# One list of 71 expert slots, waits from registers, scaling on ScalarE and residual adds on GpSimd

## The chip, the cores and the metric

The kernel runs on one core of a Trainium2 chip. The metric is device time in microseconds (us): 387.41 us is the median of three executions before the change (387.14 to 388.51). One more execution was profiled; it took 388.14 us.

## What is computed

For 32 batches of 128 tokens with 128 features, a style-modulated projection gives keys, each token attends over its own 16 heads of 8 features, and a second modulated projection gives the router's input `z`. A mixture of eight experts follows, with two experts for each token, then a layer norm and a residual:

```python
logits = z @ Wr.T + br
topk_vals, topk_idx = jax.lax.top_k(logits, 2)
topk_w = jax.nn.softmax(topk_vals, axis=-1)
for e in range(8):
    cw = jnp.sum(topk_w * (topk_idx == e), axis=-1)
    y = gelu(z @ W1[e].T + b1[e]) @ W2[e].T + b2[e]      # 128 -> 512 -> 128
    out = out + cw[:, None] * y
v = out + z
result = x + layernorm(v) * ln_w + ln_b
```

## The kernel before

The order of the work is written out by hand, engine by engine, with semaphores between the engines. The 32 batches are eight chunks of four. For every chunk VectorE (DVE) forms the scores, the softmax and the weighted sums `av` (`scores`, `less_max`, `normalise`, `attend`, lines 534 to 570), TensorE (PE) projects and transposes, ScalarE (ACT) scales, and `choose`, `place`, `weigh` route the tokens.

A routed token's row is scattered by GpSimd (POOL, L331) into the DRAM buffer `xs`, which is sorted by expert and was filled with marked empty rows at the start (L209, `xs<-fill`). A tile of 128 such rows is the work of one **slot**: SyncE (SP) reads the slot's tile and expert from `slot_tab` into registers (`value_load`, L250 and L252) and starts two transfers, tokens into `xg` and weights into `w1b` (both recorded as L209); PE transposes (L724), multiplies up (L804) and down (L818), ACT does the gelu (L432) and weights the result into `yb` (L440), and POOL scatters `yb` into the DRAM buffer `yd` (L337), in the tokens' order. Each engine's program holds the slots at fixed places between the chunks' own work.

The slots form two groups. Chunks 0 to 6 share one list of 63 slots, chunk 7 has a list of 15, with an `xs` buffer each: 78 slots. A slot stands in the program where its tile is sure to be full, or, for the last slots of a group, where the group's last chunk is routed: chunk 6 releases slots 41 to 62, chunk 7 releases 63 to 77. On SP `load_slot(n)` runs for all slots in order, and from slot 70 on one `results_in(c)`, the load of chunk c's expert results from `yd` into `av`, stands behind each of the next seven slots. The first of them waits until all of group 0 has landed. On DVE `combine` runs once for each group: `total` (L653 to L660) for each of its chunks, `inverse_deviations` (L666 to L673) for all of them together, and `finish` for each:

```python
for j in range(J):                          # L680, four of 128x128
    last = V.tensor_scalar(out=res[:, c, j], in0=yg[:, c, j, 0], scalar1=y1[:, b], scalar2=nb[:, b], ...)
link(V.tensor_tensor(out=res[:, c], in0=res[:, c], in1=lnw..., op=ALU.mult))              # L683
V.tensor_tensor(out=res[:, c], in0=res[:, c], in1=xall[:, c * J:c * J + J], op=ALU.add)   # L686
```

POOL adds `ln_b` to the residual `xall` at the start (`shift_residual`, L312). SP stores each chunk (`store`) when its `finish` is done.

Of the kernel before, what the change touches and what calls it, by code (L numbers as in the profile page):

```python
# [19 lines left out]
def adaln_ffn(nc, x, xt, heads, small, w1s, w2t, norm, b2, out):  # L20
# [7 lines left out]

    f32, i32, u32, bf16 = mybir.dt.float32, mybir.dt.int32, mybir.dt.uint32, mybir.dt.bfloat16
# [12 lines left out]
    GROUPS = (7, 1)  # L42
    G = len(GROUPS)
    FIRST = [sum(GROUPS[:g]) for g in range(G)]
    CAP = [n * J for n in GROUPS]
    KS = [TOP * J * n + E - 1 for n in GROUPS]
    SLOT0 = [sum(KS[:g]) for g in range(G)]
    K = sum(KS)
    OFFSET = E * (E - 1) // 2
    W = F + 2  # L50
    NX, NB, NY = 10, 5, 4
# [5 lines left out]
    NOWHERE = 1.0  # L57

    def group_of(c):

        g = max(g for g in range(G) if FIRST[g] <= c)
        return g, c - FIRST[g]

    def known(c):

        g, a = group_of(c)
        return SLOT0[g] + (KS[g] if a == GROUPS[g] - 1 else TOP * J * (a + 1) - E + 1)

    release = [min(c for c in range(C) if n < known(c)) for n in range(K)]

    def home(n):

        c = release[n]
        g, a = group_of(c)
        return n - SLOT0[g] - TOP * J * a + E - 1, c

    slot_at, q = {}, 0
    for n in range(K):
        q = max(q, (release[n] + 2) * PLACES + START)
        slot_at[q] = n  # L80
        q += 1
    LAST = q

    xs = [nc.dram_tensor(f"xs{g}", ((E * CAP[g] + E - 1) * 128, W), f32, kind="Internal").ap() for g in range(G)]
# [3 lines left out]
    with ExitStack() as ctx:  # L88
# [6 lines left out]
        def sem(name):  # L95
# [22 lines left out]
        xTall = sb("xTall", [F, B, N])  # L118
# [4 lines left out]
        kk = sb("kk", [128, 2, J, 2, F])  # L123
        prod = sb("prod", [128, J, R, F])
        SF = sb("SF", [128, J, 2, H, H])
        prob = sb("prob", [128, 2, J, H, H])
# [10 lines left out]
        region = sb("region", [128, G, E])  # L137
        base = sb("base", [128, 2, E])
        ended = sb("ended", [128, E], i32)
        full = sb("full", [128, C + G, E], i32)  # L140
        first = sb("first", [128, C + G, E])
# [6 lines left out]
        slotno = sb("slotno", [128, C, 2])  # L148
        slot_tab = sb("slot_tab", [128, C, 2], i32)
# [10 lines left out]

        spare = kT[:, :, :].rearrange("p j n -> p (j n)")
# [4 lines left out]
        res = prod[:, :, :, :].rearrange("p j r f -> p (j r f)")[:, 0:C * J * F].rearrange(  # L166
            "p (c j f) -> p c j f", c=C, j=J)
# [9 lines left out]
        def tiles(p):  # L177
            return p[:, :].rearrange("p (j n) -> p j n", j=J)

        names = ["heads_in", "small_in", "norm_in", "b2_in", "b2_kept", "b2_placed", "w2_in", "fill_set", "one_set",  # L180
# [5 lines left out]
                 "x_in", "x_shifted", "fin_ready", "out_done", "dve_chain"]  # L186
        s = {n: sem(n) for n in names}
        xT_in = [sem(f"xT_in{n}") for n in range(2)]
        filled = [sem(f"filled{g}") for g in range(G)]
        scattered = [sem(f"scattered{c}") for c in range(C)]  # L190
        xg_in = [sem(f"xg_in{n}") for n in range(NX)]
        w1b_in = [sem(f"w1b_in{n}") for n in range(NB)]
# [3 lines left out]
        def fills(g):  # L196

            return -(-(E * CAP[g] + E - 1) // FILL)

        def group_landed(engine, g):  # L200

            for u in range(NY):
                engine.wait_ge(y_out[u], 16 * len([n for n in range(SLOT0[g] + KS[g]) if n % NY == u]))

        with nc.Block() as block:
            @block.sync
            def _(sp):
# [7 lines left out]
                load(xTall[:, J:C * J], xt[:, J:C * J], xT_in[1])  # L215
                load(w2T[:, :, :, :], w2t, s["w2_in"])
                load(xall[:, :, :], x, s["x_in"])
# [3 lines left out]
                for g in range(G):  # L221
                    whole = xs[g].rearrange("(p r) f -> p (r f)", p=128)
                    end = (E * CAP[g] + E - 1) * W
                    for n in range(0, end, FILL * W):
                        m = min(FILL * W, end - n)
                        load(whole[:, n:n + m], rows[:, 0:m], filled[g])
# [4 lines left out]

                def results_in(c):

                    g, a = group_of(c)
# [7 lines left out]
                def load_slot(n):  # L242

                    p, c = home(n)
                    g, a = group_of(c)
                    sp.wait_ge(s["slots_ready"], c + 1)
                    sp.wait_ge(scattered[c], 16 * TOP * J)
                    if n >= NX:
                        sp.wait_ge(y_out[(n - NX) % NY], 16 * ((n - NX) // NY + 1))
                    tile = sp.value_load(slot_tab[p:p + 1, c, 1:2], min_val=0, max_val=E * CAP[g] + E - 2)  # L250
                    load(xg[:, n % NX], xs[g][bass.ds(tile * 128, 128), :], xg_in[n % NX])
                    expert = sp.value_load(slot_tab[p:p + 1, c, 0:1], min_val=0, max_val=E - 1)  # L252
                    if n >= NB:
                        sp.wait_ge(s["h_ready"], n - NB + 1)
                    load(w1b[:, n % NB], w1s[bass.ds(expert * F, F), :], w1b_in[n % NB])
# [10 lines left out]
                for c in range(FIRST[-1], C):  # L266
                    results_in(c)
# [635 lines left out]
```

## Time and profile before

| what | us |
|---|---|
| median of three executions | 387.41 |
| the profiled execution | 388.14 |
| its span, first to last instruction | 386.4 |
| DVE busy | 276.5 |
| PE busy | 277.4 |
| ACT busy | 219.4 |
| POOL busy | 190.0 |

The 1.74 us between the profiled execution and its span lie outside the instructions. PE at 72% and DVE at 72% of the span look alike, but they are busy at different times: DVE works almost without a pause while the chunks are computed, then rests while the last slots run, and works again to the end, when PE rests. The shares over the span therefore say little, and the stretches have to be read one by one. SP appears in the views as SPq, with the moments at which it issues a transfer.

### The profile page before, as it was taken

What the parts mean: (1) busy time and instruction counts of PE and PEld (TensorE: products, weight loads), DVE (VectorE), ACT (ScalarE), POOL (GpSimd) and SP (SyncE); (2) the same over time, 40 slices, a digit from 0 to 9 for tenths busy, and PEclk for the clock granted to TensorE, in tenths of its full rate; (3) what the DMA queues carried; (4) which work ended last, traced back from release to release, by engine and by line L of the source; (5) the groups of instructions that cost most, each with busy time, mean ns of one, the idle gap of its engine ahead of it and who ended that gap; (6) DMA issues with size and microseconds to landing.
All of it is one profiled execution on the core that took longest, in us unless ns stands there. A gap on an engine that the chain in (4) does not pass through costs nothing.

```text
span 386.4 us, 8021 instructions
## 1 busy us (share of the span) xinstructions
PE 277.4 (72%) x2148; PEld 247.2 (64%) x2148; DVE 276.5 (72%) x513; ACT 219.4 (57%) x659; POOL 190.0 (49%) x186
## 2 busy tenths in 40 slices
PE   4124834756758988988988996998899988888200
PEld 2004724635638986976977985997888877778100
DVE  3779999999999989989988998913000000289996
ACT  3341441444468699589689679566666665656100
POOL 6074006508408737856855874875774444424300
PEclk9999965966959999999999999999999999989755
DMA  7999996111156165246426416616676656795141
GB/s 261 412 412 413 413 406 256 35 34 37 40 138 165 39 160 141 68 108 164 110 85 167 122 58 165 159 50 171 177 204 161 162 139 158 223 316 196 57 166 54
DMA packets 33812, 65.70 MB, mean 170 GB/s; under 512 B 5751, under 2 KB 16333, under 8 KB 33387
## 3 DMA queue, kind: packets, MB, share of 16 engines
q1 hardware_dynamic: 29083, 56.47, 46.9%
q0 software_dynamic: 4544, 8.47, 6.4%
q8 instruction: 20, 0.33, 0.4%
q10 hardware_dynamic: 144, 0.26, 0.2%
q14 instruction: 21, 0.17, 0.2%
HBM read 36.64 MB, written 29.45 MB: 171 GB/s over the span
## 4 chain that ended last, share of the span: by engine, by line
DVE 34%; PE 30%; ACT 13%; issue 10%; SPq 6%; DMA 5%; POOL 2%; ACTq 0%; POOLq 0%
PE pH L804 11%; DVE av L570 8%; PE pY L818 7%; DVE prod L534 5%; ACT h L432 4%; DVE SF L536 4%; PE pO L751 4%; PE pZ L751 4%; SPq L209 3%; DVE prod L680 2%; DMA xg<-xs 2%; DVE prod L683 1%; SPq L250 1%; DVE prob L561 1%; ACT prob L400 1%
## 5 line engine op out<-in xcount | busy, mean ns | idle before, releaser
L337 POOL DMA_INDIRECT yd<-yb,xg x78 | 92.9, 1191 | 86.2 <-ACT yb L440 61.3
L331 POOL DMA_INDIRECT xs<-zrow,row_x x64 | 79.3, 1238 | 70.8 <-DMA xs<-fill 26.5
L432 ACT ACTIVATE h<-pH,w1b 128x128 f32<-128x128 f32 x312 | 89.6, 376 | 39.9 <-PE pH L804 37.5
L804 PE MATMUL pH<-xgT,w1b 128*128 128x128 f32 x624 | 88.5, 286 | 12.2 <-issue 4.4
L804 PEld LDWEIGHTS pH<-xgT,w1b 128*128 128x128 f32 x624 | 78.2, 197 | 21.5 <-issue 17.4
L818 PE MATMUL pY<-w2T,h 128*128 x624 | 84.8, 280 | 7.2 <-ACT yb L440 4.3
L818 PEld LDWEIGHTS pY<-w2T,h 128*128 128x128 f32 x624 | 77.4, 195 | 9.5 <-issue 9.5
L570 DVE TENSOR_TENSOR av<-prob,kk 128x2048 f32<-128x2048 f32 x32 | 72.1, 2314 | 0.3
L653 DVE TENSOR_TENSOR av<-av 128x512 f32<-128x512 f32 x8 | 5.4, 678 | 69.5 <-DMA av<-yd 69.5
L751 PE MATMUL pO<-ident,av 128*128 128x128 f32 x256 | 35.3, 298 | 9.4 <-DVE av L570 9.4
L534 DVE TENSOR_TENSOR prod<-pX,kk 128x4608 f32<-128x4608 f32 x8 | 39.6, 4949 | 2.8 <-ACT kk L386 2.8
L536 DVE TENSOR_REDUCE SF<-prod 128x576 f32<-128x4608 f32 x8 | 39.6, 4954 | 0.3
L751 PEld LDWEIGHTS pO<-ident,av 128*128 128x128 f32 x256 | 32.6, 156 | 10.4 <-issue 5.7
L440 ACT ACTIVATE yb<-pY,xg 128x128 f32<-128x128 f32 x78 | 30.3, 388 | 5.8 <-PE pY L820 5.8
L751 PE MATMUL pZ<-ident,av 128*128 128x128 f32 x256 | 32.1, 281 | 0.0
L751 PEld LDWEIGHTS pZ<-ident,av 128*128 128x128 f32 x256 | 29.8, 146 | 0.1
L724 PE MATMUL pG<-ident,xg 128*128 128x128 f32 x78 | 23.0, 295 | 9.0 <-DMA xg<-xs 5.8
L425 ACT COPY xgT<-pG 128x128 f32<-128x128 f32 x78 | 21.6, 277 | 3.9 <-PE pG L724 3.9
L405 ACT ACTIVATE oT<-pO,style 128x128 f32<-128x128 f32 x16 | 5.9, 367 | 30.8 <-PE pO L751 30.8
L724 PEld LDWEIGHTS pG<-ident,xg 128*128 128x128 f32 x78 | 11.2, 144 | 16.3 <-issue 8.2
L734 PE MATMUL pX<-xT,small_sb 128*128 128x512 f32 x16 | 12.8, 894 | 11.4 <-DVE SF L536 11.2
L312 POOL TENSOR_TENSOR xall<-xall,norm_sb 128x512 f32<-128x512 f32 x8 | 11.8, 1514 | 14.5 <-DMA xall<-in_x_dram 14.5
(125 smaller groups left out, 322.2 us busy)
## 6 DMA issues: line engine op xcount, KB each, us to landing
w1b<-in_w1s_dram SPq DMA_DIRECT2D x78, 258.0 KB, 2.8
xs<-fill SPq DMA_DIRECT2D x22, 780.0 KB, 21.2
xg<-xs SPq DMA_DIRECT2D x78, 65.0 KB, 2.3
av<-yd SPq DMA_DIRECT2D x8, 512.0 KB, 4.8
w2T<-in_w2t_dram SPq DMA_DIRECT2D x1, 2048.0 KB, 12.2
xall<-in_x_dram SPq DMA_DIRECT2D x1, 2048.0 KB, 17.3
out_dram<-prod SPq DMA_DIRECT2D x8, 256.0 KB, 2.0
xTall<-in_xt_dram SPq DMA_DIRECT2D x1, 1792.0 KB, 7.7
```

Source lines behind the costliest of these rows:

```text
L331: GP.indirect_dma_start(xs[g], index, zrow[:, c * J + j, t, :], None).then_inc(scattered[c], 16)
L337: GP.indirect_dma_start(yd, index, yb[:, n % NY, :], None, bounds_check=C * 128 * J * TOP - 1, oob_is_err=False).then_inc(y_out[n % NY], 16)
L425: A.copy(xgT[:, n % 2], pxg).then_inc(s["xgT_ready"], 1)
L432: last = A.activation(h[:, n % 2, q], pH[n % 2][:, 128 * q:128 * q + 128], ACT.Gelu, bias=w1b[:, n % NB, FF + q:FF + q + 1])
L440: A.activation(yb[:, n % NY], py, ACT.Copy, scale=xg[:, n % NX, F + 1:F + 2]).then_inc(s["y_ready"], 1)
L534: link(V.tensor_tensor(out=prod[:, :, :, :], in0=tiles(pX).unsqueeze(2).broadcast_to([128, J, R, F]), in1=window(c % 2, 0, J, R), op=ALU.m ...
L536: V.tensor_reduce(out=SF[:, :, 0, :, 0:R].rearrange("p j h s -> p j s h"), in_=prod[:, :, :, :].rearrange("p j r (h d) -> p j r h d", d=D) ...
L570: V.tensor_tensor(out=av[:, j].rearrange("p s (h d) -> p s h d", d=D), in0=p, in1=v, op=ALU.mult).then_inc(s["av_ready"], 1)
L724: return PE.transpose(dst, src, ident[0:n, 0:n])
L751: last = PE.matmul(tiles(pOZ[j % 2])[:, j], av[:, j, d], ident[:, :], start=d == 0, stop=d == H - 1, is_transpose=True)
L804: last = PE.matmul(pH[u][:, 128 * q:128 * q + 128], w1b[:, w, 128 * q:128 * q + 128], xgT[:, u], start=True, stop=True)
L818: PE.matmul(py, h[:, u, q], w[:, bass.ds(expert * (Q * F) + q * F, F)], start=q == 0, stop=False)
```

## The change

- The two groups become one list of 71 slots in one `xs` buffer. Chunk 6 now releases slots 41 to 48, chunk 7 releases 49 to 70, in two lists: full tiles and each expert's first unfinished one (57 slots in all up to there), then the rest.
- There are 24 `xg` buffers (10 before) and 7 `w1b` buffers (5 before), and 15 slots of chunk 7 put their weights into `pair` and `prod`, which attention has left by then. The results go to `av` instead of `prod`.
- All `results_in` stand behind all `load_slot`. Each reads four counts from the table `landed`, which DVE works out (`count_needed`), and waits for these.
- `shift_residual` moves from POOL's start to DVE, behind `count_needed`. `combine` takes the eight chunks in two halves; all eight `finish` come at the end. ACT does the scaling that was L680, behind its last slot. DVE multiplies by `ln_w`, and the residual is added by DVE for even chunks and by POOL for odd ones.
- At the start the fill of `xs` precedes the loads of `w2T` and `xall`; `xT` comes chunk by chunk, six of the loads issued by ACT.

The diff, cut to its core:

```diff
-    GROUPS = (7, 1)
-    KS = [TOP * J * n + E - 1 for n in GROUPS]
+    K = TOP * J * C + E - 1
-    NX, NB, NY = 10, 5, 4
+    NX, NB, NY = 24, 7, 4
...
                 def results_in(c):
-                    g, a = group_of(c)
                     if c == 0:
                         sp.wait_ge(s["o_ps"], J * (C + 1))
-                    if a == 0:
-                        group_landed(sp, g)
+                        sp.wait_ge(s["needs_ready"], 1)
+                    every = [16 * len(range(u, K, NY)) for u in range(NY)]
+                    count = [sp.value_load(landed[0:1, c, u:u + 1], min_val=16, max_val=every[u]) for u in range(NY)]
+                    for u in range(NY):
+                        sp.wait_ge(y_out[u], count[u])
                     rows = yd[c * 128 * J * TOP:(c + 1) * 128 * J * TOP, :]
                     load(yg[:, c], rows.rearrange("(p j t) f -> p j t f", j=J, t=TOP), y_in[c])
...
                 for n in range(K):
                     load_slot(n)
-                    early = n - (SLOT0[-1] + NB + 2)
-                    if 0 <= early < FIRST[-1]:
-                        results_in(early)
-                for c in range(FIRST[-1], C):
+                for c in range(C):
                     results_in(c)
...
+                pool.wait_ge(s["x_shifted"], C)
+                for c in range(1, C, 2):
+                    pool.wait_ge(s["weighted"], c // 2 + 1)
+                    GP.tensor_tensor(out=res[:, c], in0=res[:, c], in1=xall[:, c * J:c * J + J], op=ALU.add
+                                     ).then_inc(s["fin_odd"], 1)
...
+                def scale_results(c):
+                    act.wait_ge(s["dev_ready"], 1 + c // (C // 2))
+                    for j in range(J):
+                        b = c * J + j
+                        last = A.activation(res[:, c, j], yg[:, c, j, 0], ACT.Identity, scale=y1[:, b], bias=nb[:, b])
+                    last.then_inc(s["scaled"], 1)
...
                 def finish(c):
-                    for j in range(J):
-                        b = c * J + j
-                        last = V.tensor_scalar(out=res[:, c, j], in0=yg[:, c, j, 0], scalar1=y1[:, b], scalar2=nb[:, b],
-                                               op0=ALU.mult, op1=ALU.add)
-                    link(last)
+                    dve.wait_ge(s["scaled"], c + 1)
                     link(V.tensor_tensor(out=res[:, c], in0=res[:, c], in1=lnw.unsqueeze(1).broadcast_to([128, J, F]),
                                          op=ALU.mult))
-                    dve.wait_ge(s["x_shifted"], c + 1)
-                    V.tensor_tensor(out=res[:, c], in0=res[:, c], in1=xall[:, c * J:c * J + J], op=ALU.add
-                                    ).then_inc(s["fin_ready"], 1)
+                    if c % 2:
+                        dve.sem_inc(s["weighted"], 1)
+                    else:
+                        V.tensor_tensor(out=res[:, c], in0=res[:, c], in1=xall[:, c * J:c * J + J], op=ALU.add
+                                        ).then_inc(s["fin_ready"], 1)
...
+                complete_last()
                 list_slots(C - 1)
-                for g in range(G):
-                    combine(FIRST[g], FIRST[g] + GROUPS[g])
+                list_slots(C)
+                count_needed()
+                for c in range(C):
+                    shift_residual(c)
+                combine()
```

On SP, the program of before between the last slots: a transfer of results (`av<-yd`) stands behind a slot's weights, with no register read of its own.

```order
L209 DMA w1b<-in_w1s_dram 128x516
L209 DMA av<-yd 128x1024 [waits y_out2,y_out1,y_out3,y_out0,o_ps]
L250 TENSOR_LOAD slot_tab [waits y_out1,scattered7,slots_ready]
L250 ISA x2
L209 ISA
L209 DMA xg<-xs 128x130
L252 TENSOR_LOAD slot_tab
L252 ISA x2
L209 ISA [waits h_ready]
L209 DMA w1b<-in_w1s_dram 128x516
L209 DMA av<-yd 128x1024
```

On SP in the changed program, the end of slot 70 and the first of the eight `results_in`:

```order
L223 DMA w1b<-in_w1s_dram 128x516
L268 TENSOR_LOAD landed [waits needs_ready,o_ps]
L268 ISA x2
L268 TENSOR_LOAD landed
L268 ISA x2
L268 TENSOR_LOAD landed
L268 ISA x2
L268 TENSOR_LOAD landed
L268 ISA x2
L223 DMA av<-yd 128x1024 [waits y_out2,y_out3,y_out1,y_out0]
```

The first transfer of results has moved from behind slot 70 of 78 to behind the last slot, and four register reads stand before each of the eight.

On DVE, the program of before, behind the last slot table: the first `total` follows at once.

```order
L642 SCALAR_TENSOR_TENSOR chosen<-first,slotno,change 128x32 [waits dve_chain]
L644 TENSOR_REDUCE found<-chosen 128x2 [waits dve_chain]
L645 TENSOR_TENSOR slot_tab<-found,slotno 128x2 [waits dve_chain]
L653 TENSOR_TENSOR av<-av 128x4x128 [waits z_ready,y_in0]
L654 TENSOR_TENSOR av<-av,zrow 128x4x128 [waits dve_chain]
```

On DVE in the changed program, the same place from the middle of `count_needed` (L688 to L706; `SF` holds its intermediate tables) through the residual's shift (L712) to the first `total` (L721):

```order
L688 TENSOR_TENSOR SF<-first,full 128x72 [waits dve_chain]
L691 TENSOR_TENSOR SF<-full,last_tile 128x576 [waits dve_chain]
L694 SCALAR_TENSOR_TENSOR SF<-SF 128x576 [waits dve_chain]
L697 TENSOR_REDUCE SF<-SF 128x64 [waits dve_chain]
L699 TENSOR_TENSOR SF<-SF,last_tile 128x64 [waits dve_chain]
L701 TENSOR_REDUCE needed<-SF 128x8 [waits dve_chain]
L702 TENSOR_TENSOR through<-needed,turn_of 128x32 [waits dve_chain]
L704 TENSOR_SCALAR rounds<-through 128x32 [waits dve_chain]
L706 TENSOR_SCALAR landed<-rounds 128x32 [waits dve_chain]
L712 TENSOR_TENSOR xall<-xall,norm_sb 128x512 [waits res_in]
L712 TENSOR_TENSOR xall<-xall,norm_sb 128x512 x7
L721 TENSOR_TENSOR av<-av 128x4x128 [waits z_ready,y_in0]
```

DVE has eleven operations of `count_needed` and eight adds of 128x512 more between chunk 7's slot table and its first `total`; the adds read two operands from SBUF and follow one another without a wait.

On DVE, the program of before, the end of `inverse_deviations` and the first two `finish`:

```order
L673 SCALAR_TENSOR_TENSOR kT<-kT 128x28 [waits dve_chain]
L680 TENSOR_SCALAR prod<-av,kT 128x128 [waits dve_chain]
L680 TENSOR_SCALAR prod<-av,kT 128x128 x3
L683 TENSOR_TENSOR prod<-prod,norm_sb 128x512 [waits dve_chain]
L686 TENSOR_TENSOR prod<-prod,xall 128x512 [waits x_shifted,dve_chain]
L680 TENSOR_SCALAR prod<-av,kT 128x128 x4
L683 TENSOR_TENSOR prod<-prod,norm_sb 128x512 [waits dve_chain]
L686 TENSOR_TENSOR prod<-prod,xall 128x512 [waits x_shifted,dve_chain]
```

On DVE in the changed program, the end of the second `inverse_deviations` and the first four `finish`:

```order
L741 SCALAR_TENSOR_TENSOR kT<-kT 128x16 [waits dve_chain]
L747 TENSOR_TENSOR av<-av,norm_sb 128x4x128 [waits scaled]
L752 TENSOR_TENSOR av<-av,xall 128x4x128 [waits dve_chain]
L747 TENSOR_TENSOR av<-av,norm_sb 128x4x128 [waits scaled]
L747 TENSOR_TENSOR av<-av,norm_sb 128x4x128 [waits dve_chain,scaled]
L752 TENSOR_TENSOR av<-av,xall 128x4x128 [waits dve_chain]
L747 TENSOR_TENSOR av<-av,norm_sb 128x4x128 [waits scaled]
```

The scaling has left DVE, every second add has left it for POOL (four `av<-av,xall`, the last work in POOL's program), and all eight `finish` now stand behind the second `inverse_deviations`.

## Rows read from the trace of the kernel before

**Rows 1.** Stretches: length, busy us of PE, PEld, DVE, ACT, POOL, clock, DMA share, GB/s.
```profile
268.00:335.60 67.60, 61.15 (x509) 56.47 (x507) 0.00 (x0) 44.59 (x172) 34.51 (x36) 1.00 0.64 171
...
361.00:386.40 25.40, 0.00 (x0) 0.00 (x0) 21.88 (x65) 0.00 (x0) 0.98 (x1) 0.52 0.28 103
```

**Rows 2.** DVE in order of time, from its first `total` on: start, us, instruction.
```profile
335.69 0.69 DVE L653 TENSOR_TENSOR av<-av 128x512 f32<-128x512 f32 x1 [67.87 <-DMA av<-yd]
...
339.67 0.69 DVE L653 TENSOR_TENSOR av<-av 128x512 f32<-128x512 f32 x1 [1.23 <-DMA av<-yd]
...
342.40 0.69 DVE L653 TENSOR_TENSOR av<-av 128x512 f32<-128x512 f32 x1
...
356.20 0.18 DVE L666 TENSOR_SCALAR kT<-kT 128x28 f32<-128x28 f32 x1
...
358.85 1.11 DVE L680 TENSOR_SCALAR prod<-av,kT 128x128 f32<-128x128 f32 x4
360.00 0.69 DVE L683 TENSOR_TENSOR prod<-prod,norm_sb 128x512 f32<-128x512 f32 x1
360.72 0.69 DVE L686 TENSOR_TENSOR prod<-prod,xall 128x512 f32<-128x512 f32 x1
361.33 1.11 DVE L680 TENSOR_SCALAR prod<-av,kT 128x128 f32<-128x128 f32 x4
...
383.22 0.69 DVE L686 TENSOR_TENSOR prod<-prod,xall 128x512 f32<-128x512 f32 x1
```

**Rows 3.** SP's issues in order of time, slots 41, 49 and 70.
```profile
259.89 0.34 SPq L209 DMA_DIRECT2D xg<-xs  x1
...
279.03 0.34 SPq L209 DMA_DIRECT2D xg<-xs  x1
...
329.60 0.34 SPq L209 DMA_DIRECT2D xg<-xs  x1
330.71 0.34 SPq L209 DMA_DIRECT2D w1b<-in_w1s_dram  x1
331.25 0.33 SPq L209 DMA_DIRECT2D av<-yd  x1
```

**Rows 4.** One register read of SP (L252): count, ns, first and last start.
```profile
L252 SPq TENSOR_LOAD <-slot_tab x1: 280/280/280, 291.4 to 291.4; - x1
L252 SPq SEQ_ASSERT  x1: 18/18/18, 292.0 to 292.0; - x1
```

**Rows 5.** POOL in order of time: chunk 6's last scatter, chunk 7's last.
```profile
256.84 0.96 POOL L331 DMA_INDIRECT xs<-zrow,row_x  x1 [0.30 <-issue]
...
280.01 0.97 POOL L331 DMA_INDIRECT xs<-zrow,row_x  x1 [0.30 <-issue]
```

**Rows 6.** POOL's adds in the first chunk: count, ns (least, median, most), starts.
```profile
L312 POOL TENSOR_TENSOR xall<-xall,norm_sb x8: 1263/1268/2257, 21.4 to 30.9; 128x512 f32<-128x512 f32 x8
```

**Rows 7.** DVE in order of time, chunk 0, then the same lines in chunks 1 and 2.
```profile
30.36 1.70 DVE L561 TENSOR_TENSOR prob<-prob,rinv 128x1024 f32<-128x1024 f32 x1
32.09 3.23 DVE L570 TENSOR_TENSOR av<-prob,kk 128x2048 f32<-128x2048 f32 x1
...
60.63 1.22 DVE L561 TENSOR_TENSOR prob<-prob,rinv 128x1024 f32<-128x1024 f32 x1
...
92.94 2.28 DVE L570 TENSOR_TENSOR av<-prob,kk 128x2048 f32<-128x2048 f32 x1
```

**Rows 8.** POOL's scatters: beside DVE's L570, behind it, and beside `total`.
```profile
67.52 1.90 POOL L331 DMA_INDIRECT xs<-zrow,row_x  x1 [0.30 <-issue]
...
71.92 0.96 POOL L331 DMA_INDIRECT xs<-zrow,row_x  x1 [0.30 <-issue]
...
347.76 1.43 POOL L337 DMA_INDIRECT yd<-yb,xg  x1 [1.19 <-ACT yb L440]
```

**Rows 9.** ACT in order of time: a scaling from SBUF, and its last slot.
```profile
43.93 1.26 ACT L368 ACTIVATE xT<-xTall,style 128x128 f32<-128x128 f32 x4
...
360.19 0.37 ACT L440 ACTIVATE yb<-pY,xg 128x128 f32<-128x128 f32 x1 [1.49 <-PE pY L820]
```

More of the change, by code:

```diff
@@ L82, in adaln_ffn @@
     LAST = q
-    xs = [nc.dram_tensor(f"xs{g}", ((E * CAP[g] + E - 1) * 128, W), f32, kind="Internal").ap() for g in range(G)]
+    TILES = E * CAP + E - 1
+    xs = nc.dram_tensor("xs", (TILES * 128, W), f32, kind="Internal").ap()
     yd = nc.dram_tensor("yd", (C * 128 * J * TOP, F), f32, kind="Internal").ap()
@@ L159, in adaln_ffn, with up_weights @@
         h = sb("h", [128, 2, Q, 128])
+        late = [pair[:, n:n + W1B] for n in range(0, 4 * J * H * H - W1B + 1, W1B)]
+        flat = prod[:, :, :, :].rearrange("p j r f -> p (j r f)")
+        late += [flat[:, n:n + W1B] for n in range(0, J * R * F - W1B + 1, W1B)]
+        LATE = next(n for n in range(K) if chunk_of(release[n]) == C - 1)
+        assert K - LATE <= NB + len(late)
+        def up_weights(n):
+            if LATE <= n < LATE + len(late):
+                return late[n - LATE], None
+            m = n if n < LATE else n - len(late)
+            return w1b[:, m % NB], m - NB
+        left = SF[:, :, :, :, :].rearrange("p j a h s -> p (j a h s)")
+        holds = left[:, 0:C * LISTS * E].rearrange("p (c r e) -> p c r e", c=C, r=LISTS)
+        shift = left[:, 1024:1024 + LISTS * E].rearrange("p (r e) -> p r e", e=E)
+        slot_of = left[:, 1280:1280 + C * E].rearrange("p (c e) -> p c e", e=E)
         spare = kT[:, :, :].rearrange("p j n -> p (j n)")
@@ L214, in _ @@
                 load(b2_sb[:, :], b2, s["b2_in"])
-                load(xTall[:, J:C * J], xt[:, J:C * J], xT_in[1])
-                load(w2T[:, :, :, :], w2t, s["w2_in"])
-                load(xall[:, :, :], x, s["x_in"])
+                load(x_in[:, 1], xt[:, J:2 * J], xT_in[1])
                 sp.wait_ge(s["fill_set"], 1)
                 rows = fill[:, :, :].rearrange("p r f -> p (r f)")
-                for g in range(G):
[L222 to L226, printed above, removed]
+                whole = xs.rearrange("(p r) f -> p (r f)", p=128)
+                for n in range(0, TILES * W, FILL * W):
+                    m = min(FILL * W, TILES * W - n)
+                    load(whole[:, n:n + m], rows[:, 0:m], s["filled"])
+                load(w2T[:, :, :, :], w2t, s["w2_in"])
+                load(xall[:, :, :], x, s["res_in"])
                 sp.wait_ge(s["b2_split"], 1)
@@ L269, in _ @@
                     store(c)
+                for u in range(NY):
+                    sp.wait_ge(y_out[u], 16 * len(range(u, K, NY)))
                 sp.wait_ge(s["out_done"], 16 * C)
@@ L460, in _ @@
                 keys(0)
+                load_tokens(2)
                 act.wait_ge(s["const1"], 1)
@@ L648, in total, with shift_residual @@
+                def shift_residual(c):
+                    if c == 0:
+                        dve.wait_ge(s["res_in"], 16)
+                    V.tensor_tensor(out=xall[:, c * J:c * J + J], in0=xall[:, c * J:c * J + J],
+                                    in1=lnb.unsqueeze(1).broadcast_to([128, J, F]), op=ALU.add
+                                    ).then_inc(s["x_shifted"], 1)
                 def total(c):
```

225 lines of the change are left out of this document (127 added, 98 removed).

## The prediction, made before the changed kernel ran

> **What bounds the kernel now.** I read first the stretches, then DVE, SP and POOL in order of time, because the shares over the whole span mix stages with different limits. The stretches [rows 1] show that the tail has two halves. From 268 us to 335.6 us DVE does nothing and PE is busy for 61.15 of 67.60 us: the slots run. From 361 us to the end PE does nothing and DVE is busy for 21.88 of 25.40 us: the end is DVE's. DVE in order of time [rows 2] says when that second half begins: its first `total` starts at 335.69 us, after 67.87 us of waiting for a transfer of results, and from there it works almost without a gap to 383.91 us (383.22 + 0.69). The last store takes the remaining 2.5 us. So two numbers decide: when the first results reach DVE, and how long DVE's tail is from there.
>
> What brings the first results is SP. Its issues [rows 3] go from slot 41 at 259.89 us to slot 70 at 329.60 us, 29 slots in 69.71 us, 2.40 us for each, and the results' transfer is issued at 331.25 us and meets DVE 4.44 us later. A slot costs SP two register reads and two issues; from tokens to weights 1.11 us passes. PE, busy for 90% of its stretch, keeps the same pace, so shorter slot work on PE alone would not help.
>
> **The change part by part.** All sums are on the clock of the profiled execution: 386.4 us of span and 1.74 us around it, 388.14 us; the median shown is 0.73 us lower.
>
> *Start.* POOL's eight residual adds leave the first chunk. One add takes 1.27 us alone, 2.26 us where DVE got in its way [rows 6], and DVE lost time to them too: L561 took 1.70 us against 1.22, the first L570 3.23 us against 2.28 [rows 7], together 0.48 + 0.95 = 1.43 us. DVE bounds the chunks, so I take **-1.4**; the bounds are 0 and -1.4. The fill that now comes earlier, the later `w2T` and `xall` and the small token loads on ACT I cost at nothing: ACT's queue has idle time there in every chunk, and if that cover were gone it would be one issue of 0.34 us, the duration of such an issue on SP [rows 3], for each of the two chunks in which slots already run, 0.7 us.
>
> *Chunk 7's scatter.* Slot 49 now needs it; before, slots 49 to 62 covered it. The last scatter starts at 280.01 us, and behind chunk 6's last one, at 256.84 us, slot 41's tokens were issued 3.05 us later [rows 5, 3]. Beside these scatters DVE now has `count_needed` and eight residual adds. Such adds hold POOL up: a scatter took 1.90 us beside L570 and 0.96 us without [rows 8]. Bounds: 0, and 5.8 us if POOL gets nothing done beside the eight adds (8 x 0.69, the duration of L686 [rows 2]) and 0.3 us of the tables'. The nearest row is the scatter of 1.43 us beside `total`, whose operations have the same 0.69 us, 0.47 us more than 0.96. POOL starts one each 1.27 us (0.97 + 0.30 [rows 5]); eight adds are some 5 us, so four meet them, and by the listed order a table's operation falls on one scatter before them for a shorter time: 4.3 x 0.47, I take **+2.0**. Slot 49's tokens: 280.01 - 1.4 + 2.0 + 3.05 = 283.7 us.
>
> *Slots 49 to 70 on SP.* From 279.03 to 329.60 us before: 50.57 us for 21 steps [rows 3]. The first 15 have one more wait; between 0 and 0.34 us each (an issue) I take 0.07, near the lower end because the wait is already met: 1.0 us. Slot 70's tokens: 335.3; its weights 1.11 us later: 336.4 us. PE idles some 3 us before slot 48 and runs behind SP from there; it is covered as long as the results are not waited for. I worked out the routing from the given inputs: 67 of the 71 slots have rows, chunks 0 to 5 need slots up to 59, chunk 6 slot 60, chunk 7 slot 66. These are ten and four slots, 24 and 10 us, ahead of the last issue, or for chunk 7 also seven results' issues. So the worked-out waits find their counts reached, and what sets the first results is that they stand behind slot 70 in SP's queue.
>
> *The results' issues.* A register read starts at 291.4 us and its last part at 292.0 us [rows 4]: 0.6 us. Between 0.28 (its first part) and 0.77 (1.11 less the issue of 0.34) I take 0.6. Four reads, the waits and an issue are 2.4 + 0.15 + 0.34 = 2.9 us for each chunk. The first is issued at 336.4 + 0.34 + 2.55 = 339.3 us, and reaches DVE 4.44 us later, at **343.7 us, 8.0 us later than before**.
>
> *DVE's tail.* `total` takes 2.73 us for each chunk (339.67 to 342.40), `inverse_deviations` 2.65 us (356.20 to 358.85) [rows 2]; for 16 columns in place of 28 I take 2.55. In the first half SP's pace of 2.9 rules, 3 x 0.2 us more. Eight totals and two inverses: 21.8 + 0.6 + 5.1 = 27.5 us; the end is at 371.2 us. Then `finish`: a multiply 0.72 us (360.00 to 360.72), an add 0.61 us (360.72 to 361.33): 4 x 1.33 + 4 x 0.75 = 8.3 us. The scaling is ACT's now, 1.26 us for four from SBUF [rows 9]; chunks 0 to 3 are scaled before, since ACT is past its last slot well before 371 us (360.19 us even with 78 slots), and 4 to 7 are done 5.1 us after the second inverse, when DVE is still at chunk 3 or 4: hidden; without that cover it would be 1.3 us.
>
> *The adds on POOL.* Three of the four run beside DVE. Between 0 and 3 x 1.27 = 3.8 us DVE loses; the row nearest is the first L570, which met an add just begun and lost 0.95 us [rows 7]. In `finish` the add is released when DVE has just multiplied, so DVE's next operation goes first and the one behind it meets the whole add: 1.0 each, **+3.0**. The fourth add ends the chain: 1.27 us and 0.15 us of hand-over [rows 6]. The store takes 2.5 us as before. So 371.2 + 8.3 + 3.0 + 1.4 + 2.5 = 386.4 us, the span of before.
>
> The Trainium skill ("SBUF — State Buffer", section "SBUF: two separate sides") states that GpSimd and a DVE operation with two SBUF inputs exclude each other for the whole instruction. By that rule three adds cost 3.8 us and the time would be 0.8 us longer; the trace has 0.95 us as the largest loss, and agrees in kind.
>
> In sum DVE starts 8.0 us later and its tail is 50.7 - 42.7 = 8.0 us shorter. Seven slots go, some 17 us of SP's time, but the end is not at the slots: 14 slots that hid chunk 7's scatter go with them, and seven chunks' results lose their early place. I forecast **387.2 us** against the median of 387.41.
>
> **Rivals.**
>
> *Fewer collisions, faster.* If POOL's scatters slip between DVE's adds, and POOL's final adds take DVE's gaps, 2.0 + 3.0 us are too much. For it: the scatters in the trace got through beside back-to-back L570, one for each. Against: each of them took 1.90 us. With a quarter of the losses left it is 387.2 - 3.75 = 383.5 us.
>
> *POOL locked out, slower.* The place is chunk 7's last scatters; the mechanism is that the eight adds follow one another without a wait and POOL gets in behind the last of them. It costs up to 5.8 us in place of 2.0, giving 391.0 us, and decides the sign (slower by over 0.5%) from a total delay of about 4.1 us. For it: the adds have no waits between them [the listing]. Against: L570 follows L570 in the same way, and POOL got in once between each two.
>
> [...]
>
> *The slots are the end after all.* If the tail were PE's or SP's work, seven slots x 2.40 us = 16.8 us would go: 369 us with the gain at the start. Against it stands that PE does nothing in the last 25 us [rows 1].
>
> *The change does not do what it says:* that the waits let results in earlier. It is in my forecast that they do not; if they did, through a quicker way from slot 70, DVE's totals would be limited by 2.73 us and at most 3 us would go, 384 us.
>
> **How the numbers follow.** Forecast 0.50, with a range of its own from 385.0 to 389.5; fewer collisions 0.26; locked out 0.14; the slots 0.04; the waits help 0.06. This measurement can tell 0.5%, 1.9 us, from no change. Of the forecast's half, 0.05 fall under 385.5 us and 0.05 over 389.35; of fewer collisions 0.21 are faster; of locked out 0.11 slower; of the waits 0.04 faster; the slots are faster. Faster 0.34, same 0.50, slower 0.16. The range of 383.0 to 390.5 takes in the ends of the two collision terms, and leaves out the slots and the tails.
>
> **What would show it.** Right: SP issues slot 49 near 284 us, the first results near 339 us and the others 2.9 us apart; DVE's first `total` starts near 344 us; POOL's scatters at 270 to 280 us are longer than 0.97 us; residual adds on DVE at the end take over 1.5 us when POOL adds; the last instruction before the store is POOL's. Wrong: a wait of SP for a count before the results, or for slot 66; DVE waiting for `scaled`; PE or ACT at work in the last 20 us; or L561 in the first chunk still at 1.70 us.

## The result: slower, and the end is not the last store

The changed kernel takes 393.19 us (median of four, 392.23 to 394.40), the kernel before beside it 387.89 us; the ratio is 1.0139, 95% interval 1.0102 to 1.0176. The forecast was 387.2 us and no change, the range ended at 390.5: both missed. The profiled execution took 392.23 us with a span of 390.5 us.

The slices of the page of the changed kernel (40 equal slices, busy share in tenths; four of its rows) show what answers to the stretches of [rows 1].

```profile
PE   4126635648579978988988987998768988910000
...
DVE  3779999999999989979979979519400000099980
ACT  3341440553486798698699488385636666705330
POOL 5000028128228547747747856867734345320040
```

The last slice, 380.7 to 390.5 us, shows 0 on all four: only 0.6 us of POOL's last add fall in it, less than a tenth. Before, DVE worked to 2.5 us from the end [rows 2]. So there are some 9 us at the end in which nothing computes. The slots are done early, as they should be with seven fewer: ACT's last `yb`, in order of time (start, us, instruction), starts at 343.42 us, before at 360.19 us [rows 9], 16.8 us earlier.

```profile
343.42 0.37 ACT L453 ACTIVATE yb<-pY,xg 128x128 f32<-128x128 f32 x1 [1.49 <-PE pY L893]
```

What fills the end is seen in the program's closing instructions, which all have one line number. The view is by line, for the changed kernel: engine (a q marks its sequencer) and operation, count, ns (least, median, most), first and last start.

```profile
L219 POOLq EVENT_SEMAPHORE  x2: 17/17/17, 390.3 to 390.4; - x2
...
L219 ACTq DRAIN  x1: 4612/4612/4612, 370.1 to 370.1; - x1
L219 POOLq DRAIN  x1: 10206/10206/10206, 380.0 to 380.0; - x1
L219 DVEq DRAIN  x1: 17/17/17, 380.1 to 380.1; - x1
...
L219 SPq DRAIN  x1: 7/7/7, 383.9 to 383.9; - x1
L219 SPq EVENT_SEMAPHORE  x1: 17/17/17, 390.4 to 390.4; - x1
...
```

Each engine ends with a DRAIN, an instruction of its sequencer that ends behind the engine's last work (ACT's at 370.1 + 4.6 = 374.7 us, its last scaling at 374.65 us), and then meets the others at an EVENT_SEMAPHORE. SP, which waits for the last store, is done at 383.9 us. POOL's DRAIN starts with its last add and ends at 380.05 + 10.21 = 390.26 us; all others wait for it until 390.4 us. POOL's last add is over at 381.34 us, so the DRAIN lasts **8.9 us longer than POOL's work**, and 6.4 us longer than anything else in the program. The chain of waits of the changed kernel (start, us, what) hints at it only faintly, since it shows of the DRAIN just the part beside the add:

```profile
376.81 1.26 POOL av L363
378.07 1.98 issue
380.05 1.30 POOLq L219
```

The same instruction was in the kernel before, and did no harm there. It by line, and POOL's last scatter in order of time:

```profile
L205 POOLq DRAIN  x1: 9362/9362/9362, 361.1 to 361.1; - x1
```

```profile
361.35 0.98 POOL L337 DMA_INDIRECT yd<-yb,xg  x1 [0.41 <-issue]
```

The DRAIN ran from 361.12 to 370.49 us, 8.16 us past that scatter (361.35 + 0.98), while DVE had work until 383.9 us. It was hidden behind 13.4 us of DVE's tail, because POOL had nothing to do at the end. The change gave POOL the last work of the program and took the cover away.

The rest of the changed kernel came out near the forecast. SP in order of time (start, us, issue; x8 is eight issues in a row), against [rows 3]:

```profile
283.91 0.33 SPq L223 DMA_DIRECT2D xg<-xs  x1
...
333.82 0.33 SPq L223 DMA_DIRECT2D xg<-xs  x1
...
338.07 19.12 SPq L223 DMA_DIRECT2D av<-yd  x8
...
369.71 12.03 SPq L223 DMA_DIRECT2D out_dram<-av  x8
```

Slot 49 is issued at 283.91 us, slot 70 at 333.82 us, and the eight transfers of results from 338.07 us on, 2.7 us apart. DVE in order of time, against [rows 2]:

```profile
341.73 0.69 DVE L721 TENSOR_TENSOR av<-av 128x512 f32<-128x512 f32 x1 [63.66 <-DMA av<-yd]
...
344.83 0.69 DVE L721 TENSOR_TENSOR av<-av 128x512 f32<-128x512 f32 x1 [0.36 <-DMA av<-yd]
...
368.18 0.18 DVE L741 SCALAR_TENSOR_TENSOR kT<-kT 128x16 f32<-128x16 f32 x1
...
371.16 1.64 DVE L752 TENSOR_TENSOR av<-av,xall 128x512 f32<-128x512 f32 x1
372.72 2.63 DVE L747 TENSOR_TENSOR av<-av,norm_sb 128x512 f32<-128x512 f32 x2
...
375.99 2.63 DVE L747 TENSOR_TENSOR av<-av,norm_sb 128x512 f32<-128x512 f32 x2
...
379.26 0.68 DVE L747 TENSOR_TENSOR av<-av,norm_sb 128x512 f32<-128x512 f32 x1
```

DVE's first `total` starts 6.0 us later than before and its last multiply ends 4.0 us earlier than before's last add. POOL in order of time, chunk 7's scatters and the four adds at the end. DVE's eight residual shifts run from 273.12 to 278.06 us. Of the three transfers that start beside them, the scatter at 273.74 us is not longer, and the scatter at 275.01 us and the `yd` transfer at 276.81 us are, by half a microsecond each. The last scatter, at 279.92 us, starts when the shifts are over:

```profile
273.74 0.97 POOL L334 DMA_INDIRECT xs<-zrow,row_x  x1 [0.30 <-issue]
275.01 1.49 POOL L334 DMA_INDIRECT xs<-zrow,row_x  x1 [0.30 <-issue]
276.81 1.53 POOL L340 DMA_INDIRECT yd<-yb,xg  x1 [0.30 <-ACT yb L453]
...
279.92 0.97 POOL L334 DMA_INDIRECT xs<-zrow,row_x  x1 [0.31 <-issue]
...
370.49 1.75 POOL L363 TENSOR_TENSOR av<-av,xall 128x512 f32<-128x512 f32 x1 [24.95 <-DVEq L750]
373.53 1.26 POOL L363 TENSOR_TENSOR av<-av,xall 128x512 f32<-128x512 f32 x1 [1.29 <-DVEq L750]
...
380.08 1.26 POOL L363 TENSOR_TENSOR av<-av,xall 128x512 f32<-128x512 f32 x1 [2.01 <-DVEq L750]
```

### The profile page after: what moved, and what is told of

Same layout as the page of the kernel before. It is cut to its first block, busy times and chain, and to the rows that moved or that the text cites. A ratio compares the mean times of both kernels' runs of the same rounds, so it can differ in the third digit from the quotient of the medians.

```text
span 390.5 us, 7668 instructions
## 1 busy us (share of the span) xinstructions
PE 260.5 (67%) x2022; PEld 231.3 (59%) x2022; DVE 277.4 (71%) x506; ACT 221.3 (57%) x649; POOL 176.6 (45%) x173
## 4 chain that ended last, share of the span: by engine, by line
DVE 33%; PE 23%; issue 11%; ACT 11%; SPq 9%; DMA 6%; POOL 3%; POOLq 0%; ACTq 0%; DVEq 0%
DVE av L596 7%; PE pH L877 6%; DVE prod L560 5%; PE pY L891 5%; SPq L223 4%; DVE SF L562 4%; PE pO L823 4%; PE pZ L823 4%; ACT h L445 2%; SPq L251 2%; SPq L253 2%; DMA xg<-xs 2%; DVE kT L725 2%; POOL yd L340 1%; DMA xs<-zrow,row_x 1%
## 5 line engine op out<-in xcount | busy, mean ns | idle before, releaser
L340 POOL DMA_INDIRECT yd<-yb,xg x71 | 85.8, 1208 | 77.4 <-ACT yb L453 56.2
L891 PE MATMUL pY<-w2T,h 128*128 x568 | 76.4, 278 | 6.8 <-ACT yb L453 4.4
L445 ACT ACTIVATE h<-pH,w1b 128x128 f32<-128x128 f32 x224 | 64.6, 380 | 22.0 <-PE pH L877 20.9
L891 PEld LDWEIGHTS pY<-w2T,h 128*128 128x128 f32 x568 | 69.7, 193 | 9.3 <-issue 9.3
L596 DVE TENSOR_TENSOR av<-pair 128x2048 f32<-128x2048 f32 x32 | 71.2, 2286 | 0.3
L877 PE MATMUL pH<-xgT,w1b 128*128 128x128 f32 x448 | 64.4, 289 | 7.7 <-issue 4.3
L877 PEld LDWEIGHTS pH<-xgT,w1b 128*128 128x128 f32 x448 | 57.2, 200 | 14.2 <-issue 12.8
L721 DVE TENSOR_TENSOR av<-av 128x512 f32<-128x512 f32 x8 | 5.4, 671 | 64.0 <-DMA av<-yd 64.0
L560 DVE TENSOR_TENSOR prod<-pX,pair 128x4608 f32<-128x4608 f32 x8 | 39.6, 4952 | 2.8 <-ACT pair L398 2.8
L453 ACT ACTIVATE yb<-pY,xg 128x128 f32<-128x128 f32 x71 | 27.7, 390 | 4.9 <-PE pY L893 4.9
L516 ACT ACTIVATE av<-av,kT 128x128 f32<-128x128 f32 x32 | 12.5, 479 | 18.3 <-DVE kT L741 18.3
L796 PEld LDWEIGHTS pG<-ident,xg 128*128 128x128 f32 x71 | 10.2, 143 | 19.7 <-DMA xg<-xs 10.6
```

What stands on the lines that cost most here:

```text
L340: GP.indirect_dma_start(yd, index, yb[:, n % NY, :], None, bounds_check=C * 128 * J * TOP - 1, oob_is_err=False).then_inc(y_out[n % NY], 16)
L445: last = A.activation(h[:, n % 2, q], pH[n % 2][:, 128 * q:128 * q + 128], ACT.Gelu, bias=weights[:, FF + q:FF + q + 1])
L453: A.activation(yb[:, n % NY], py, ACT.Copy, scale=xg[:, n % NX, F + 1:F + 2]).then_inc(s["y_ready"], 1)
L560: link(V.tensor_tensor(out=prod[:, :, :, :], in0=tiles(pX).unsqueeze(2).broadcast_to([128, J, R, F]), in1=window(c % 2, 0, J, R), op=ALU.m ...
L596: V.tensor_tensor(out=av[:, j].rearrange("p s (h d) -> p s h d", d=D), in0=p, in1=v, op=ALU.mult).then_inc(s["av_ready"], 1)
L796: return PE.transpose(dst, src, ident[0:n, 0:n])
```

## The experiments

The theory: POOL's closing DRAIN, whose length comes from the indirect transfers that POOL issued, is exposed as soon as POOL has the last work. The rivals: the adds on POOL cost by themselves (DVE held up, a late store), or the register reads and the waits before the results cost it. Times below are medians with their lowest and highest; ratios are to the kernel before, run beside them.

**POOL out of the tail.** DVE adds all eight residuals; POOL ends with its last scatter.

```diff
...
-                pool.wait_ge(s["x_shifted"], C)
-                for c in range(1, C, 2):
-                    pool.wait_ge(s["weighted"], c // 2 + 1)
-                    GP.tensor_tensor(out=res[:, c], in0=res[:, c], in1=xall[:, c * J:c * J + J], op=ALU.add
-                                     ).then_inc(s["fin_odd"], 1)
...
-                    if c % 2:
-                        dve.sem_inc(s["weighted"], 1)
-                    else:
-                        V.tensor_tensor(out=res[:, c], in0=res[:, c], in1=xall[:, c * J:c * J + J], op=ALU.add
-                                        ).then_inc(s["fin_ready"], 1)
+                    V.tensor_tensor(out=res[:, c], in0=res[:, c], in1=xall[:, c * J:c * J + J], op=ALU.add
+                                    ).then_inc(s["fin_ready"], 1)
```

> The changed kernel, but DVE adds the residual of all eight chunks and POOL's last work is the last slot's scatter. Theory A (the end is POOL's final DRAIN, some 9 us behind its last work, which before lay beside DVE's tail): finish takes 8 x 1.33 = 10.6 us from 368.3 us, the store ends 2.5 us later, and the DRAIN, from 345 to 354 us, is hidden: span 381.5 us, 383.2 us of time, 1.2% faster than the kernel before. Theory B (the loss is in the tail's other parts: results behind the last slot, chunk 7's wait): only the collisions and the hand-over go, 13.0 - 10.6 = 2.4 us: span 388 us, 390 us.

Measured: 383.63 us (383.14 to 384.46), ratio 0.9883 (0.9859 to 0.9908). This one edit takes 9.6 us off the changed kernel's median and makes it faster than before. The closing instructions of this kernel, and DVE's adds:

```profile
L219 POOLq DRAIN  x1: 10099/10099/10099, 345.2 to 345.2; - x1
...
L219 DVEq DRAIN  x1: 730/730/730, 379.3 to 379.3; - x1
...
L219 SPq DRAIN  x1: 7/7/7, 382.5 to 382.5; - x1
L219 SPq EVENT_SEMAPHORE  x1: 17/17/17, 382.7 to 382.7; - x1
...
L744 DVE TENSOR_TENSOR av<-av,xall x8: 691/692/692, 370.0 to 379.3; 128x512 f32<-128x512 f32 x8
```

The DRAIN is as long as ever, 10.1 us, but it now runs from 345.2 to 355.3 us, and the end comes 0.2 us behind SP. DVE's eight adds take 0.69 us each, and the eight `finish` take 10.6 us from the end of the second inverse (369.15 + 0.17 us) to the end of the last add (379.27 + 0.69 us). With four adds on POOL the same part took 13.0 us, 368.36 to 381.34 us. So the adds on POOL also cost by themselves, 2.4 us, and behind them the DRAIN 6.4 us: the theory and the first rival are both true, the DRAIN with the larger share. The two make 8.8 us. The two profiled executions lie 7.8 us apart, because the second inverse ends 1.0 us later in this one; the 9.6 us are between the medians.

**The DRAIN by itself, earlier.** The changed kernel with all its adds on POOL, and one more DRAIN behind POOL's last scatter, where POOL waits anyway.

```diff
                         results_out(slot_at[q - 1])
+                GP.drain()
                 pool.wait_ge(s["x_shifted"], C)
```

> The changed kernel with one more DRAIN on POOL, directly behind the last slot's scatter (at 345.5 us), before its four adds. Theory A1 (a DRAIN waits once for what POOL's software transfers left behind): the early DRAIN ends near 354.5 us, where POOL is idle anyway, and the final one takes under 2 us: span 384 us, 386 us of time. Theory A2 (POOL's last DRAIN has a price of its own, whatever came before): the final one still takes 9 us: span 390.5 us, 392.5 us.

Measured: 386.92 us (384.67 to 388.44, ten runs), ratio 0.9951 (0.9927 to 0.9975): 6.3 us under the changed kernel by the medians, 7.3 us by the two ratios, for one instruction that computes nothing. POOL's two DRAINs, the closing one and the added one:

```profile
L219 POOLq DRAIN  x1: 1364/1364/1364, 382.6 to 382.6; - x1
...
L360 POOLq DRAIN  x1: 10097/10097/10097, 346.4 to 346.4; - x1
```

The added one takes the 10.1 us, and the closing one is down to 1.36 us, of which 1.26 are the add beside it: it ends 0.07 us behind the add. The cost is paid once, by whichever DRAIN comes first behind the transfers. This settles it: the 6.4 us at the end are the DRAIN's. The time is also close to the forecast's 387.2 us, which is what the forecast amounted to: the changed kernel without this DRAIN.

**The other way round.** The kernel before, with chunk 7's residual add alone moved to the end of POOL's program.

```diff
...
+                pool.wait_ge(s["weighted"], 1)
+                c = C - 1
+                GP.tensor_tensor(out=res[:, c], in0=res[:, c], in1=xall[:, c * J:c * J + J], op=ALU.add
+                                 ).then_inc(s["fin_ready"], 1)
...
-                    V.tensor_tensor(out=res[:, c], in0=res[:, c], in1=xall[:, c * J:c * J + J], op=ALU.add
-                                    ).then_inc(s["fin_ready"], 1)
+                    if c == C - 1:
+                        dve.sem_inc(s["weighted"], 1)
+                    else:
+                        V.tensor_tensor(out=res[:, c], in0=res[:, c], in1=xall[:, c * J:c * J + J], op=ALU.add
+                                        ).then_inc(s["fin_ready"], 1)
```

> The kernel before, with the residual add of chunk 7 alone moved from DVE to POOL's end. Theory A: DVE ends its multiply at 383.2 us, the add on POOL ends at 384.6 us, and the DRAIN ends 8 to 9 us later: span 393 us, +7 us (1.7%), in a kernel that has no other part of the change. Theory B: the hand-over costs 0.7 us: span 387.1 us.

Measured: 395.21 us (394.82 to 396.64), ratio 1.0197 (1.0165 to 1.0228). One add of 128x512, moved, makes the kernel before 7.2 us slower. POOL's closing DRAIN there, by line, and its last add, in order of time:

```profile
L205 POOLq DRAIN  x1: 9474/9474/9474, 383.5 to 383.5; - x1
```

```profile
383.56 1.25 POOL L359 TENSOR_TENSOR prod<-prod,xall 128x512 f32<-128x512 f32 x1 [21.05 <-DVEq L691]
```

It ends 383.51 + 9.47 - (383.56 + 1.25) = 8.2 us behind the add, like the 8.16 us that it lasted unseen before. POOL had been idle for 21 us by then, and all its transfers had landed, since DVE had worked on their results: the DRAIN does not wait for transfers still under way.

**What its length depends on.** Two kernels with more DRAINs were run once each. The first puts one at the end of POOL's passes 0, 1, 2 and 4 in the changed kernel:

```diff
                                 places(c, 4 + 2 * t + j // 2, 5 + 2 * t + j // 2)
+                    if c in (0, 1, 2, 4):
+                        GP.drain()
```

> The changed kernel with DRAINs on POOL behind the passes of chunks 0, 1, 2 and 4 of its program (0, 8, some 10 and some 24 indirect transfers since the one before); read are their lengths, not the time. If the price goes by the number of transfers since the last DRAIN (9 us for 135: 0.067 us each): 0, 0.5, 0.7 and 1.6 us behind the last transfer, and 6 to 7 us at the end. If it is a fixed price of any DRAIN that follows an indirect transfer: 8 to 9 us for each but the first. If it belongs to the last DRAIN alone: under 1.5 us for the four, 9 us at the end.

The second takes the kernel with all adds on DVE, and drains behind the results of three late slots:

```diff
                         results_out(slot_at[q - 1])
+                        if slot_at[q - 1] in (48, 54, 60):
+                            GP.drain()
```

> As e1_dve_adds, with DRAINs on POOL behind the results of slots 48, 54 and 60; read are their lengths behind POOL's last work. If the price goes by the number of indirect transfers since the last DRAIN, with a start of 1.2 us and 0.06 us for each (from 1.7 us for 8, 7.5 us for 91, 8.9 us for 135): 8.0 us for the first (113), 1.6 us for the next two (6 each) and 1.8 us for the final one (10). If it is a price by time or place: about 9 us for each.

Measured: 390.73 us and 384.12 us, one run each. DRAINs by line, each with a window of its own: of the first kernel two added ones and the closing one, then of the second two added ones:

```profile
L358 POOLq DRAIN  x1: 41/41/41, 6.8 to 6.8; - x1
...
L358 POOLq DRAIN  x1: 12551/12551/12551, 59.2 to 59.2; - x1
...
L219 POOLq DRAIN  x1: 8797/8797/8797, 380.0 to 380.0; - x1
```

```profile
L361 POOLq DRAIN  x1: 10507/10507/10507, 293.5 to 293.5; - x1
...
L361 POOLq DRAIN  x1: 3892/3892/3892, 311.4 to 311.4; - x1
```

A DRAIN's own duration counts the work that it was queued behind, so the table takes its end less the end of POOL's last instruction before it, and sets it against the indirect transfers that POOL had issued since the DRAIN before.

| indirect transfers since the last DRAIN | us behind POOL's last work | kernel |
|---|---|---|
| 0 | 0.07 | one more DRAIN, its closing one |
| 6, 6, 10 | 2.7, 2.2, 2.7 | late DRAINs |
| 8, 9, 27 | 1.72, 1.77, 2.42 | DRAINs in the passes |
| 91 | 7.5 | the same, its closing one |
| 113 | 9.3 | late DRAINs, the first |
| 135 | 8.9 | the changed kernel |
| 142 | 8.2 | the kernel before, and with one add moved |

That it depends on the transfers since the last DRAIN holds in the large: nothing without any, about 2 us behind a few, 7.5 to 9.3 us behind many. It is no price by time: with 135 transfers it is 8.9 us right behind the last of them (345.2 us, all adds on DVE) and 8.9 us some 35 us later, behind four adds (380.0 us, the changed kernel). Nor is it proportional: 6 to 27 transfers show no order, and 113 took longer than 142. The sizes were expected as 0, 0.5, 0.7, 1.6 and 6 to 7 us for the passes, and 8.0, 1.6, 1.6 and 1.8 us for the late ones. But for the first, all are larger, the small ones by 0.6 to 1.2 us, where transfers had only just been issued. The law stays open. What does not show in time is the 9.3 us in which POOL stood still from 294.7 to 304.0 us in the second kernel: its one run of 384.12 us is within what the same kernel without these DRAINs spreads over, up to 384.46 us.

**The other losses, and what the register waits are worth.** From here on all adds are DVE's. First, DVE's eight residual shifts also wait until chunk 7 is scattered:

```diff
                         dve.wait_ge(s["res_in"], 16)
+                        dve.wait_ge(scattered[C - 1], 16 * TOP * J)
```

> As e1_dve_adds, and DVE starts its eight residual shifts only when chunk 7's scatter has landed. If DVE's shifts hold up POOL's scatter, as the prediction has it, the two operations of POOL that took 1.49 and 1.53 us in place of 0.97 go back, slot 49 starts 1.1 us earlier and so does the end: 382.5 us against 383.6. If the delay of slot 49 comes from elsewhere (transfers that land late): no change, 383.6 us. Shifts that lie later cost nothing, DVE is idle until 341 us.

Measured: 382.05 us (381.32 to 383.32), ratio 0.9846 (0.9809 to 0.9882), 1.6 us less than without the wait by the medians of two series; the intervals of the two ratios overlap a little, so this size is the least certain of all here. Nor is it shown that the wait gives all of it. In the profiles one scatter is 0.5 us shorter than without the wait (0.96 us in place of 1.46), while slot 49's tokens are issued 3.1 us behind the start of the last scatter in place of 4.9 us, and the kernel without register reads below, which has no such wait, has 3.05 us there too. In order of time, POOL's last scatter of chunk 7, and DVE's shifts:

```profile
279.20 0.96 POOL L334 DMA_INDIRECT xs<-zrow,row_x  x1 [0.30 <-ACT yb L448]
```

```profile
281.64 4.90 DVE L708 TENSOR_TENSOR xall<-xall,norm_sb 128x512 f32<-128x512 f32 x8 [7.84 <-DMA xs<-zrow,row_x]
```

DVE waits 7.84 us and loses nothing, since its next work comes at 340 us. Of the eight scatters seven take 0.95 or 0.96 us, and one, beside `count_needed`, takes 1.22 us.

Second, on top of that, SP reads the counts of chunks 0 and 1 before slot 49, where it stands waiting for chunk 7's scatter:

```diff
...
                 for n in range(K):
+                    if n == LATE:
+                        sp.wait_ge(s["needs_ready"], 1)
+                        read_counts(0)
+                        read_counts(1)
                     load_slot(n)
...
```

> As e5_shift_later, and SP reads the counts of chunks 0 and 1 while it waits for chunk 7's scatter, so that no register read stands between slot 70 and the first two results. If the results' place in SP's queue sets DVE's start, the first results are issued 2.2 us earlier and the end follows by as much: 380.3 us. If DVE's start hangs on something else (slots that have not landed), the time stays at 382.5 us.

Measured: **380.24 us** (379.65 to 380.73), ratio 0.9792 (0.9754 to 0.9831), 8.2 us faster than the kernel before and the best of all here. Against the run without the early reads it is 1.8 us less by the medians. The first issue of results comes at 334.29 us, 1.64 us behind slot 70's tokens (332.65 us) where the changed kernel took 4.25 us, and DVE runs from its first `total` on without a gap. SP's issues of results, then DVE:

```profile
334.29 17.09 SPq L223 DMA_DIRECT2D av<-yd  x8
```

```profile
338.76 0.69 DVE L729 TENSOR_TENSOR av<-av 128x512 f32<-128x512 f32 x1 [51.45 <-DMA av<-yd]
...
341.42 0.66 DVE L729 TENSOR_TENSOR av<-av 128x512 f32<-128x512 f32 x1
```

Third, the kernel with the adds on DVE, without register reads: SP waits once until all 71 slots have landed, and then issues all eight transfers.

```diff
...
-                        sp.wait_ge(s["needs_ready"], 1)
-                    every = [16 * len(range(u, K, NY)) for u in range(NY)]
-                    count = [sp.value_load(landed[0:1, c, u:u + 1], min_val=16, max_val=every[u]) for u in range(NY)]
-                    for u in range(NY):
-                        sp.wait_ge(y_out[u], count[u])
+                        for u in range(NY):
+                            sp.wait_ge(y_out[u], 16 * len(range(u, K, NY)))
...
```

> As e1_dve_adds, with the register reads and the worked-out waits taken out: all results wait for all 71 slots, with constants. If the worked-out waits find their counts reached and let results in ahead of the last slots, as the prediction has it, the first results are issued when slot 70 has landed, near 347.5 us in place of 338.1, and from there DVE's tail takes as long: +9 us, 392.6 us. If the 32 reads cost more than the waits give (the reads take 2.2 us for each chunk), it is faster than 383.6 us.

Measured: 391.81 us (389.74 to 392.65, ten runs), ratio 1.0073 (1.0044 to 1.0103): 8.2 us more than with the counts by the medians, 7.4 us by the two ratios. SP's results and DVE's first `total`, each in order of time:

```profile
344.89 3.82 SPq L223 DMA_DIRECT2D av<-yd  x8
```

```profile
348.57 0.69 DVE L713 TENSOR_TENSOR av<-av 128x512 f32<-128x512 f32 x1 [70.16 <-DMA av<-yd]
```

Leaving out the reads gains nothing, because waiting for the last slots costs more than they did: the first results are issued 12.8 us behind slot 70's tokens (344.89 - 332.11) in place of 4.2 us. So the rival that the waits and reads were the loss falls. The reads ahead of the first results cost 1.8 us, but the waits that they serve are worth 7 to 8 us: with the adds on DVE the kernel is 1.2% faster than the one before with them, and 0.7% slower without.

## Why the prediction was wrong

The step that failed is in "The adds on POOL": "The fourth add ends the chain: 1.27 us and 0.15 us of hand-over [rows 6]. The store takes 2.5 us as before." The end was taken to be the last store's landing. Behind the last add there is also POOL's DRAIN, and it is longer than the store: 8.9 us against 2.5 us (381.34 to 383.9 us). The sum's own add ended at 386.4 - 2.5 = 383.9 us. With the 8.16 us that the DRAIN took in the kernel before, and 0.2 us to the end, the span is 392.3 us and the time 394.0 us on the clock of the profiled execution, 393.3 us by the median; measured 393.19. So close a fit is partly luck: in the profiled execution POOL's last add ends 2.6 us earlier than the sum has it, and the DRAIN lasts 0.8 us longer than 8.16 us. Nothing new had to be known for this. The DRAIN was in the trace of before, 9.36 us long, in the stretch from 361 us on of which [rows 1] say that POOL is busy for 0.98 us. It was not read, because instructions of a sequencer are not counted as busy, and because a tail of 13 us on DVE lay over it. In the forecast's own terms, it stood at nothing, and no cover was named for it. A small slip beside it: the sum of 386.4 us of span gives 386.4 + 1.74 - 0.73 = 387.4 us, and the forecast of 387.2 us names no term for the other 0.2 us.

The other terms, on the profiled executions:

- *Start*, -1.4 us: right. Chunk 7's router starts at 258.08 us in place of 259.54, -1.46 us.
- *Chunk 7's scatter*, +2.0 us: measured +1.3 us. Two transfers took about 0.53 us more than 0.97 to 1.0 us, and one, beside `count_needed`, 0.26 us. Slot 49 came 4.0 us behind the last scatter, not 3.05 us, so its issue at 283.91 us fits the forecast of 283.7 by two errors that cancel.
- *Slots 49 to 70*: slot 70 at 333.82 us, forecast 335.3. The steps took 2.38 us each; the 1.0 us for one more wait per slot was not there.
- *The results' issues*: the first 4.25 us behind slot 70's tokens, forecast 4.0. The 32 reads of the changed kernel by line:

```profile
L268 SPq TENSOR_LOAD <-landed x32: 260/266/303, 335.4 to 356.2; - x32
L268 SPq FUSED_REGOPS  x32: 147/147/159, 336.0 to 356.5; - x32
L268 SPq SEQ_ASSERT  x32: 18/18/18, 336.2 to 356.7; - x32
```

  The pace of the issues is 2.7 us, forecast 2.9, and the first transfer met DVE 3.7 us later, not 4.4: first `total` at 341.73 us, forecast 343.7.
- *DVE's tail*: from there to the end of the second inverse 26.6 us, forecast 27.5.
- *Scaling on ACT*, hidden: right. The last sixteen operations took 6.3 us behind the second inverse, forecast 5.1. The DRAIN of ACT ends at 374.7 us (370.1 + 4.6), behind its last scaling, and no row of DVE's `finish` names ACT as what it waited for.
- *DVE beside POOL's adds*, +3.0 us: right. The one add took 1.64 us in place of 0.69, and two pairs of multiplies 2.63 us where the two alone take 1.4 us. The losses are 0.95 us and, by the pairs, 1.2 us each, together 3.4 us. The Trainium skill ("SBUF — State Buffer", section "SBUF: two separate sides") has GpSimd and a DVE operation with two SBUF inputs, as these have, exclude each other for a whole instruction; three adds of 1.26 us would then cost 3.8 us. The trace has 3.4 us and nearly agrees.

So the work and the store ended at 383.9 us, 2.5 us ahead of the forecast span of 386.4 us: the sum of the rest was a little pessimistic, and the DRAIN put 6.4 us behind it. The rival that ended on the slower side, POOL locked out at chunk 7's scatter, had the right sign for a wrong reason: its delay was 1.3 us and not 5.8. The rival of fewer collisions was met in a small part only: at chunk 7's scatter they cost 1.3 us and not 2.0, but at the end POOL's adds cost a little more than the forecast said. "The slots are the end after all" falls as argued: PE's and ACT's last slot ended 16.8 us earlier, and the time grew.

In "the change does not do what it says" the forecast had the waits let nothing in earlier. Against the kernel before that holds. Against one list of 71 slots without them they are worth 7 to 8 us, with the adds on DVE.

What stays open: by which law the DRAIN grows, and why POOL's scatters and SP's slot 49 vary between executions of nearly the same program (slot 49 at 283.91 us in the changed kernel, 285.45 us with the adds on DVE).

## What to carry to other kernels

A program ends when the last engine's closing DRAIN ends, which need not be at the last store, so read the DRAIN of each engine and what covers it before giving an engine the last work. On an engine that has issued many indirect transfers, do not put the last step of the chain; if it must be there, let it drain once earlier, where it waits anyway. A step that is moved to an idle engine can cost the engine that it left as well, while both work: here four adds of 0.69 us went from DVE, and the `finish` grew by 2.4 us.

## What the runs showed of the hardware

POOL's DRAIN is not a fixed price: 0.07 us with no indirect transfer since the DRAIN before, 1.7 to 2.7 us behind 6 to 27 of them, 7.5 to 9.3 us behind 91 to 142, in no order within either group. It takes that time even 21 us after POOL's last transfer, when the data of all has been used, and only once: the closing DRAIN behind an added one ended 0.07 us behind POOL's last add. In the changed kernel the closing DRAIN of SP took 7 ns and that of DVE 17 ns. Beside DVE's eight residual shifts, adds of 128x512 that follow one another, two of the three transfers that POOL issued took 1.49 and 1.53 us in place of 0.97 to 1.0 us, and one took 0.97 us: POOL was not locked out.
